# Graph attention with a mixture of 16 experts: the first expert product with its weights held fixed and loaded for each tile

### Which function is being tuned?

```python
x = x + gnn(layernorm(x), adj, a0, a1, a2, a3, bias)
x = x + ffn(layernorm(x), gate_w, gate_b, w1, w2, w3)

def gnn(h, adj, a0, a1, a2, a3, bias):
    e_k = leaky(einsum('bid,bjd->bij', h * a_k[:, 0], h))        # k = 0..3
    alpha = sigmoid(where(adj == k + 1, e_k, -max))              # adj == 0: -max
    return einsum('bij,bjd->bid', alpha, h) + bias

def ffn(x, gate_w, gate_b, w1, w2, w3):                          # E=16, D=128, HIDDEN=256
    probs = softmax(x @ gate_w + gate_b)
    top_probs, top_idx = top_k(probs, 2); top_probs /= sum(top_probs)
    dispatch = sum(one_hot(top_idx) * top_probs)
    hidden = silu(x @ w1[e]) * (x @ w2[e])                       # for each expert e
    return sum over e of dispatch[e] * (hidden @ w3[e])
```

### What was edited?

In a tile's first product the expert's weights are now the stationary operand, in four blocks of 128 columns, and the tile's transposed rows are the moving one. The hidden values then come out already transposed, so the two transposes between the products and their part of the copy by ScalarE are gone, and the pipeline of a tile is a step shorter. The weights of this product are no longer kept in SBUF: for each tile 256 KB of them are loaded from DRAM into a ring of eight buffers, and SyncE reads the tile's expert for it. The adjacency arrives with its axes exchanged, so its transposes, the copy of them and their waits are gone. `x`, `adj`, `w1`, `w2`, `w3` and the output are laid out on the host so that each partition's data is contiguous, and the rows of `expert_rows` are numbered so that a partition's eight rows of a group are contiguous.

```diff
...
 NEW = TPG + E - 1
 LAST = TILES - (TPG * (GROUPS - 1) - (E - 1))
 LIST = TILES + LAST
-DEPTH = 4
+DEPTH = 3
+HRING = 4
+WRING = 8
 
 
 
...
 
 
         xall = sb("xall", [P, G * D])
-        w12 = sb("w12", [P, E * 2 * HID])
+        wt = [sb(f"wt{r}", [P, 2 * HID]) for r in range(WRING)]
         w3s = sb("w3s", [P, E * 2 * D])
         adji = [sb(f"adji{b}", [P, GB * P], I32) for b in range(2)]
         adjb = sb("adjb", [P, GB * P], BF16)
...
             sp.dma_start(gw[:, :], gate_w).then_inc(s_small, 16)
             load_x(1, 1)
             load_adj(1, 1)
-            w12v = w12[:, :].rearrange("p (e w h) -> p e w h", e=E, w=2)
             sp.wait_ge(s_x[0], 16)
             load_x(2, 0)
-            sp.dma_start(w12v[:, :, 0, :], w1.rearrange("e d h -> d e h")).then_inc(s_w, 16)
-            sp.dma_start(w12v[:, :, 1, :], w2.rearrange("e d h -> d e h")).then_inc(s_w, 16)
-            sp.dma_start(w3s[:, :].rearrange("p (e c o) -> p e c o", e=E, c=2),
-                         w3.rearrange("e (c p) o -> p e c o", c=2)).then_inc(s_w, 16)
+            sp.dma_start(w3s[:, :], w3d).then_inc(s_w, 16)
 
             sp.wait_ge(s_pad0, 1)
             sp.dma_start(xs[DUMMY:DUMMY + E * P, :].rearrange("(e p) r -> p e r", p=P), padx[:, :, :]).then_inc(s_dummy, 16)
...
                             sp.wait_ge(s_pads, 16 * E)
 
                     row = sp.value_load(tiles[0:1, 1, bass.ds(tile(s, c), 1)], min_val=0, max_val=XS_ROWS // P - 1)
+                    e = sp.value_load(tiles[0:1, 0, bass.ds(tile(s, c), 1)], min_val=0, max_val=E - 1)
+                    wait(sp, s_hp, tile(s, c - WRING) + 1)
+                    sp.dma_start(wt[c % WRING][:, :], w12d[bass.ds(e * P, P), :]).then_inc(s_wt[c % WRING], 16)
                     wait(sp, s_y[c % YRING], 16 * lap(s, c - RING, YRING))
                     sp.dma_start(xg[c % RING][:, :], xs[bass.ds(row * P, P), :]).then_inc(s_xg[c % RING], 16)
                 if step == "F" and isinstance(s, int):
...
                            allow_small_or_imprecise_dtypes=True).then_inc(s_c, 1)
             nc.gpsimd.memset(one17[:, :], 1.0).then_inc(s_c, 1)
             nc.gpsimd.iota(tok[:, :].rearrange("p (u c g) -> p u c g", c=2, g=GB),
-                           pattern=[[2 * P * GB, GROUPS], [1, 2], [2 * P, GB]], base=0, channel_multiplier=2).then_inc(s_c, 1)
+                           pattern=[[2 * P * GB, GROUPS], [1, 2], [2, GB]], base=0, channel_multiplier=2 * GB).then_inc(s_c, 1)
             nc.gpsimd.iota(padi[:, :], pattern=[[P, E]], base=2 * TOKENS, channel_multiplier=1).then_inc(s_c, 1)
             nc.gpsimd.iota(padi2[:, :], pattern=[[P, E]], base=2 * TOKENS + E * P, channel_multiplier=1).then_inc(s_c, 1)
             pool.wait_ge(s_c, 14)
...
                     wait(pe, s_x1, u - 1)
                     for g in range(GB):
                         last = nc.tensor.transpose(bT[:, g * P:(g + 1) * P], hN[b][:, g * D:(g + 1) * D], ident[:, :])
-                    last.then_inc(s_th, 1)
-
-                    wait(pe, s_adjb, u + 1)
-                    wait(pe, s_adjT, u)
-                    wait(pe, s_rt, u * RT - (3 * RT - 1))
-                    for g in range(GB):
-                        last = nc.tensor.transpose(adjTp[:, g * P:(g + 1) * P], adjb[:, g * P:(g + 1) * P], identb[:, :])
                     last.then_inc(s_th, 1)
                 if step in ("E01", "E23"):
 
...
 
             def slot_f(s, b, c):
                 u = s * 2 + b
-                x_, h_, t_, o_ = c, c - 1, c - 3, c - DEPTH
+                x_, h_, o_ = c, c - 1, c - DEPTH
                 if (c + TPG * LAG) % (2 * TPG) == 0:
                     held.clear()
                 if isinstance(s, int) and tile(s, c) == 0:
-                    pe.wait_ge(s_w, 48)
-
-                if has(s, x_) or has(s, t_):
+                    pe.wait_ge(s_w, 16)
+
+                if has(s, x_):
                     if (c + TPG * LAG) % TPG == 0 and not (isinstance(s, int) and u - 4 > GROUPS):
 
                         wait(pe, s_list, u - 4)
 
-                    wait(pe, s_xh, tile(s, c))
-                    last = None
-                    if has(s, x_):
-                        wait(pe, s_xg[x_ % RING], 16 * lap(s, x_, RING))
-                        last = nc.tensor.transpose(bXH[:, 0:P], xg[x_ % RING][:, 0:D], ident[:, :])
-                    if has(s, t_):
-                        wait(pe, s_hid, tile(s, t_) + 1)
-                        for h in range(2):
-                            last = nc.tensor.transpose(bXH[:, (1 + h) * P:(2 + h) * P], hid[t_ % 2][:, h * P:(h + 1) * P], ident[:, :])
-                    last.then_inc(s_tp, 1)
+                    wait(pe, s_xT, tile(s, x_))
+                    wait(pe, s_xg[x_ % RING], 16 * lap(s, x_, RING))
+                    nc.tensor.transpose(bX[:, 0:P], xg[x_ % RING][:, 0:D], ident[:, :]).then_inc(s_tp, 1)
                 if has(s, h_):
-                    e = expert(s, h_)
-
-
-                    wait(pe, s_xh, tile(s, h_) + 1)
+
+                    wait(pe, s_wt[h_ % WRING], 16 * lap(s, h_, WRING))
+                    wait(pe, s_xT, tile(s, h_) + 1)
                     wait(pe, s_hid, tile(s, h_) - 1)
-                    nc.tensor.matmul(bH[h_ % 2][:, :], xh[h_ % 2][:, 0:P], w12[:, bass.ds(e * (2 * HID), 2 * HID)],
-                                     start=True, stop=True).then_inc(s_hp, 1)
+                    for j in range(4):
+                        last = nc.tensor.matmul(bH[h_ % 2][:, j * P:(j + 1) * P], wt[h_ % WRING][:, j * P:(j + 1) * P],
+                                                xT[h_ % 2][:, :], start=True, stop=True)
+                    last.then_inc(s_hp, 1)
                 e = expert(s, o_) if has(s, o_) else None
-                if has(s, x_) and (c + TPG * LAG) % (2 * TPG) != 2 * TPG - 1:
-
-                    expert(s, x_)
+                if has(s, o_ + 1) and (c + TPG * LAG) % (2 * TPG) != 2 * TPG - 1:
+
+                    expert(s, o_ + 1)
                 if has(s, o_):
 
-                    wait(pe, s_xh, tile(s, c))
+                    wait(pe, s_hid, tile(s, o_) + 1)
                     wait(pe, s_yo, tile(s, o_))
                     for h in range(2):
-                        last = nc.tensor.matmul(bO[:, 0:D], xh[(c - 1) % 2][:, (1 + h) * P:(2 + h) * P],
+                        last = nc.tensor.matmul(bO[:, 0:D], hid[o_ % HRING][:, h * P:(h + 1) * P],
                                                 w3s[:, bass.ds(e * (2 * D) + h * D, D)], start=(h == 0), stop=(h == 1))
                     last.then_inc(s_o, 1)
 
...
                 u = s * 2 + b
                 if step == "EVA":
 
-                    wait(act, s_th, u * 2 + 2)
-                    wait(act, s_mask, u)
-                    nc.scalar.activation(adjT[:, :], adjTp[:, :], ACT.Copy).then_inc(s_adjT, 1)
-
+                    wait(act, s_th, u + 1)
                     wait(act, s_e, u * GB)
                     scaled(0)
                 if step == "EVB":
...
 
 
                     act.wait_ge(s_adj[b], s * 16 + 16)
-                    wait(act, s_th, u * 2)
+                    wait(act, s_mask, u)
                     nc.scalar.activation(adjb[:, :], adji[b][:, :], ACT.Copy).then_inc(s_adjb, 1)
                 if step == "H2T":
                     wait(act, s_t2, u + 1)
                     wait(act, s_lg, u)
                     nc.scalar.activation(h2T[:, :], bT[:, :], ACT.Copy).then_inc(s_h2T, 1)
                 if step == "F":
-                    x_, h_, t_, o_ = c, c - 1, c - 3, c - DEPTH
-                    if has(s, x_) or has(s, t_):
-                        lo = 0 if has(s, x_) else P
-                        hi = 3 * P if has(s, t_) else P
-                        wait(act, s_tp, tile(s, c) + 1)
-
-                        wait(act, s_hp, tile(s, c) - 1 if has(s, c - 2) else 0)
-                        wait(act, s_o, tile(s, c) - 4)
-                        nc.scalar.activation(xh[c % 2][:, lo:hi], bXH[:, lo:hi], ACT.Copy).then_inc(s_xh, 1)
+                    x_, h_, o_ = c, c - 1, c - DEPTH
+                    if has(s, x_):
+                        wait(act, s_tp, tile(s, x_) + 1)
+
+                        wait(act, s_hp, tile(s, x_) - 1)
+                        nc.scalar.activation(xT[x_ % 2][:, :], bX[:, 0:P], ACT.Copy).then_inc(s_xT, 1)
                     if has(s, h_):
                         wait(act, s_hp, tile(s, h_) + 1)
                         wait(act, s_hid, tile(s, h_) - 1)
...
                     if has(s, h_):
                         wait(dve, s_sl, tile(s, h_) + 1)
 
-                        wait(dve, s_tp, tile(s, h_) + 2)
-                        v.tensor_tensor(hid[h_ % 2][:, :], sl[h_ % 2][:, :], bH[h_ % 2][:, HID:2 * HID], ALU.mult).then_inc(s_hid, 1)
+                        wait(dve, s_o, tile(s, h_) - (HRING - 1))
+                        v.tensor_tensor(hid[h_ % HRING][:, :], sl[h_ % 2][:, :], bH[h_ % 2][:, HID:2 * HID], ALU.mult).then_inc(s_hid, 1)
```

(58 more changed lines are left out.)

### What did one profiled run look like?

How to read it: one execution, slowest core, us unless ns; L and a number is a source line. 1 busy time by engine, 2 the same in 40 slices (tenths; PEclk the granted TensorE clock), 3 DMA queues, 4 the chain that set the end, 5 groups by cost and what they waited for, 6 DMA issues and landing times.

```text
span 887.7 us, 23413 instructions
## 1 busy us (share of the span) xinstructions
PE 748.1 (84%) x4551; PEld 508.1 (57%) x4584; DVE 583.3 (66%) x2980; ACT 591.0 (67%) x1458; POOL 559.7 (63%) x596
## 2 busy tenths in 40 slices
PE   5677769999998999999999999999998895099930
PEld 4565636666665666666666666666665674066620
DVE  5477767777776777777777777777767442045635
ACT  4375558778786878787878787877776564056720
POOL 2004454777767777777777777777777777745640
PEclk9999969999999999999999999999999998589975
DMA  8702232333323333333333333332222222189959
GB/s 258 209 25 64 68 83 79 98 97 98 97 92 95 95 98 95 96 97 96 95 95 98 95 95 95 98 96 85 77 74 76 78 80 70 51 253 308 321 182 325
DMA packets 132290, 104.09 MB, mean 117 GB/s; under 512 B 16016, under 2 KB 122512, under 8 KB 132224
## 3 DMA queue, kind: packets, MB, share of 16 engines
q1 hardware_dynamic: 97952, 59.06, 24.5%
q0 software_dynamic: 17376, 35.90, 11.1%
q10 hardware_dynamic: 16896, 8.39, 3.2%
HBM read 57.97 MB, written 45.32 MB: 116 GB/s over the span
## 4 chain that ended last, share of the span: by engine, by line
PE 46%; issue 15%; POOL 12%; DMA 10%; ACT 10%; DVE 3%; SPq 2%; ACTq 0%; DVEq 0%; POOLq 0%
PE bH L605 15%; PE bO L616 8%; PE bE L508 8%; POOL dispatched L458 5%; DMA dispatched<-hx,slot 5%; POOL expert_rows L473 5%; PE bXH L597 4%; PE bT L519 3%; PE bXH L593 3%; ACT hx L650 2%; ACT sc L645 2%; DMA dispatched<-padx 2%; PE bR L535 2%; DVE sel_lk L883 2%; PE bT L527 2%
## 5 line engine op out<-in xcount | busy, mean ns | idle before, releaser
L473 POOL DMA_INDIRECT expert_rows<-yo,xg x271 | 267.8, 988 | 128.1 <-issue 70.8
L458 POOL DMA_INDIRECT dispatched<-hx,slot x256 | 253.9, 992 | 109.9 <-issue 89.9
L605 PE MATMUL bH<-w,xh 128*128 x542 | 282.9, 604 | 0.1
L616 PEld LDWEIGHTS bO<-w3s,xh 128*128 128x128 f32 x1084 | 161.2, 192 | 146.5 <-issue 144.1
L1042 DVE TENSOR_TENSOR hid<-sl,bH 128x256 f32<-128x256 f32 x271 | 113.6, 419 | 136.8 <-ACT sl L724 128.3
L720 ACT ACTIVATE xh<-bXH 128x384 f32<-128x384 f32 (+1 forms) x274 | 136.2, 497 | 73.4 <-PE bXH L597 65.4
L616 PE MATMUL bO<-w3s,xh 128*128 x1084 | 169.4, 279 | 5.6 <-issue 3.4
L883 DVE COPY_PREDICATED sel_lk<-mask,bE 128x256 f32<-128x256 uint16 x256 | 113.1, 442 | 57.3 <-PE bE L508 37.9
L508 PE MATMUL bE<-sc,hT 128*128 128x512 f32 x256 | 127.4, 621 | 19.1 <-ACT hT L668 14.7
L724 ACT ACTIVATE sl<-bH 128x256 f32<-128x256 f32 x271 | 108.0, 399 | 41.2 <-PE bH L605 39.1
L728 ACT ACTIVATE yo<-bO,xg 128x128 f32<-128x128 f32 x271 | 104.2, 385 | 15.3 <-PE bO L616 8.4
(11 more groups left out here) (112 smaller groups left out, 954.2 us busy)
## 6 DMA issues: line engine op xcount, KB each, us to landing
xg<-dispatched SPq DMA_DIRECT2D x271, 65.0 KB
xall<-in_x SPq DMA_DIRECT2D x32, 256.0 KB
adji<-in_adj SPq DMA_DIRECT2D x32, 256.0 KB
sc<-expert_rows SPq DMA_DIRECT2D x16, 512.0 KB, 5.1
out_x<-xall ACTq DMA_DIRECT2D x32, 256.0 KB, 4.9
expert_rows<-yo,xg POOLq DMA_INDIRECT x271
w<-in_L_ffn_w SPq DMA_DIRECT2D x2, 2048.0 KB, 14.6
dispatched<-hx,slot POOLq DMA_INDIRECT x256
```

What stands on the lines that cost most here:

```text
L458: nc.gpsimd.indirect_dma_start(out=xs[:, :], out_offset=bass.IndirectOffsetOnAxis(ap=slot[b][:, n:n + 1], axis=0), in_=hx[b][:, n * ROW:(n ...
L473: nc.gpsimd.indirect_dma_start(out=y[:, :], out_offset=bass.IndirectOffsetOnAxis(ap=xg[o % RING][:, D:D + 1].bitcast(U32), axis=0), in_=yo ...
L605: nc.tensor.matmul(bH[h_ % 2][:, :], xh[h_ % 2][:, 0:P], w12[:, bass.ds(e * (2 * HID), 2 * HID)], start=True, stop=True).then_inc(s_hp, 1)
L616: last = nc.tensor.matmul(bO[:, 0:D], xh[(c - 1) % 2][:, (1 + h) * P:(2 + h) * P], w3s[:, bass.ds(e * (2 * D) + h * D, D)], start=(h == 0) ...
```

### How long did it take before?

| | before |
|---|---|
| time, median of 3 runs | 888.65 us (888.34 to 889.52) |
| the profiled execution, its time / its span | 889.5 us / 887.7 us |
| busy: PE / PEld | 748.1 us (84%) / 508.1 us (57%) |
| busy: DVE / ACT / POOL | 583.3 us (66%) / 591.0 us (67%) / 559.7 us (63%) |
| mean granted TensorE clock | 0.942 |
| DMA | 104.09 MB, mean 117 GB/s, 132290 packets |

### What was predicted before the run?

The prediction took TensorE to set the steady pace, with GpSimd little over 1 us a group behind. Its terms, -17 us steady, -12 us start and +16 us end, summed to -13 us: 875 us, between 850 and 898.

### Did it help?

The edit cost 9.3% of the run time.

| | before | after |
|---|---|---|
| time, median | 889.09 us (888.34 to 890.66, 4 runs) | 970.96 us (969.39 to 975.88, 4 runs) |
| ratio to before | | 1.0928, 95% interval 1.0885 to 1.0971 |
| profiled span | 887.7 us | 968.3 us |
| first tile load issued | 120.6 us | 112.8 us |
| last pad scatter starts | 772.6 us | 818.1 us |

The kernel became slower by 82 us. The table splits the 80.6 us between the two spans: the start gives 7.8 us, the long middle costs 53.3 us, the end costs 35.1 us.

What follows compares the result with a forecast made beforehand.

Steps and rivals of the forecast that it cites:

- TensorE thus gains about 2 us a group; GpSimd lets through 0.7 us of it, -17 us: Steady stretch: TensorE sets the pace, GpSimd stands close behind; about 0.7 us a group over some 24 groups, -17 us.
- an estimate of 1.2 us: First product per tile: eight short matmuls would take 1.2 us, against 1.03 us before.
- The floor of 20.3 us a group: GpSimd in the steady stretch: 16 scatters a group at 1.23 us each, with its memset, about 20.3 us.
- At the start, -12 us: Start: loads of w1 and w2, 4.2 MB, leave it; 18 us of transfer, of which -12 us counted.
- The end pays, +16 us: 31 us for the weights' bytes less 15 us given back: After the pad scatters: weight loads for about 39 tiles cost 31 us, perhaps 15 us comes back, +16 us.
- the term of 31 us for the bytes: End: weights of 39 tiles, 10.2 MB, need 31 us at 324 GB/s.
- the 15 us given back: End: longer packets for row loads and stores, and TensorE's gain, return perhaps 15 us.
- The strongest way to a slower kernel: the stream delays the scatters' landing, and the end pays in full, 908 us: Steady stretch gains nothing, end pays 31 us in full: 908 us; slower by over 0.2% had chance 0.26.

### Why was the prediction wrong?

The prediction said 875 us (850 to 898), 13 us faster; measured were 971 us, 82 us slower. The main cause is that SyncE, which starts the loads, could no longer keep up with the second, register-addressed load of each tile. The prediction added up three terms, a gain of 17 us in the steady stretch, of 12 us at the start, and a loss of 16 us at the end. Below, the middle is the time from the first load of a tile's rows to the last scatter of padding rows, and the end is what follows.

**The main cause, which no term held: SyncE.** For each of the 271 tiles the change gives SyncE a second read of a register from memory, the instructions that go with it, a wait, and a load with a register address. Its loop body grows from 122 to 225 instructions. It then needs mostly 2.2 to 2.7 us for a tile, and 8 tiles, with two more loads, must fit into a group of about 22 us. Two runs show it, one from each side. The changed kernel without one VectorE wait took 961.3 us; when SyncE also loaded the weights from a fixed address and did not read the expert, with every byte still moved, it took 893.2 us (below, "SyncE eased" means this kernel). The kernel before with SyncE's work for one more load a tile, at 16 KB a load, took 959.0 us and not 891.0 us. That is 68 us each way, of which a part in the second run is due to its small loads: they cost SyncE 0.2 us more each than loads of 256 KB. With 16 KB a tile in the changed kernel too, easing SyncE gave 32 us (930.3 to 898.2 us), so the 68 us are SyncE's work together with the bytes that run beside it. Which of the two instructions costs more, the register read or the register address, was not separated; nor was a load from one fixed block of DRAM compared with an equally cheap load from changing blocks. The VectorE wait was worth another 10 us (below), and the two edits together bring the changed kernel back from 971.0 to 893.2 us. The prediction looked for the bound among engines that have a busy row. SyncE has none; its slack before, 308.7 us of waits for tile lists, which the change cut to 71.7 us, shows only in its waits.

The Trainium skill says in DMA: Bandwidth & Descriptors, under "Latency and other measured facts", that a `tensor_load` costs at least about 600 ns. The trace is in keeping with that: behind the pad scatters SyncE started a weight load 2.34 us after the one before (873.29 and 875.63 us; 2.18 us at the least), and with the register read and the register address both taken away 1.49 us after (796.82 and 798.31 us), 0.7 to 0.85 us less for the two together; the read alone was not measured. The same page, under "Issuing engines are not separate DMA queues", holds the time that a sequencer (the part of an engine that reads its instructions and starts its DMAs) needs to start a DMA to be usually small beside the DMA. Here the measurement decides otherwise: with every byte moved, taking work off SyncE gave 68 us, and with SyncE eased, taking 65 MB away gave nothing.

**"TensorE thus gains about 2 us a group; GpSimd lets through 0.7 us of it, -17 us."** The size of the products was right: 1.16 us a tile against an estimate of 1.2 us, and in the kernel with SyncE eased 120.0/110 = 1.09 us. TensorE did become freer: with SyncE eased it was busy 273.1 us from 300 to 600 us, and 290.0 us in the kernel before. The step that failed is that this lets the group run faster. With SyncE eased the middle took 654.6 us (705.3 us in the changed kernel), before 652.0 us, so even 0.7 us a group didn't come through. GpSimd's scatters kept their pitch (219 in 219.4 us busy and 52.2 us of issue gaps, 1.24 us each), and its idle time beyond these gaps stayed too: in 300 us, 31.0 + 42.3 - 52.2 = 21.1 us, before 34.2 + 42.5 - 55.5 = 21.2 us. The floor of 20.3 us a group that the prediction worked out from busy time and gaps left these waits out. ScalarE's wait for the scatters to land grew, to 43.9 us in 300 us, before 25.3 us: the chain from GpSimd's last scatter of a group over its landing and the rows `hx` to GpSimd again looks like what holds the group at 21.8 us. That was read from the traces and no run tested it.

**"At the start, -12 us."** Right in kind, too large: the first tile load came 7.8 us earlier, and the stretch from 20 to 40 us, where VectorE was busy 7.5 us before, had it at 12.4 us.

**"The end pays, +16 us: 31 us for the weights' bytes less 15 us given back."** The end paid 35.1 us, near the full 31 us, which would have looked like a proof. It isn't. With a sixteenth of the bytes of each tile the end took 150.9 us, no less than in the changed kernel (150.2 us); with all bytes and SyncE eased it took 123.9 us, and 128.0 us with a sixteenth of them. So the term of 31 us for the bytes had no counterpart in these runs; what the end pays is SyncE's time. After the last pad scatter SyncE needed 65.3 us until the last row load was issued before the change, 107.4 us after it, and 76.8 us eased. These 11.5 us more than before cover the 8.8 us by which the end is still longer then; that is read from the traces, and no run tested it. Of the 15 us given back, the rows show the part of the stores: from 780 to 840 us the queue of the output's stores had a share of 20.9% for 3.76 MB before, and 15.3% for 3.41 MB with SyncE eased and a sixteenth of the weights. The queue of the loads shows no such gain, 67.6% for 12.02 MB and 59.4% for 9.98 MB.

**"The strongest way to a slower kernel: the stream delays the scatters' landing, and the end pays in full, 908 us."** Right was only that the bytes can cost time in the steady stretch. ScalarE's single waits for the scatters did grow, from at most 2.6 us to at most 5.7 us. But with SyncE eased they come to 43.9 us of 300 with all bytes and to 44.4 us with a sixteenth of them, so there the bytes don't make them. The bytes mattered only while SyncE was full: there 65 MB less gave 31 us (961.3 to 930.3 us), with SyncE eased nothing (893.2 and 898.2 us). SyncE itself waits for the scatters ahead of a group's loads, 37.9 us with all bytes and 6.0 us with a sixteenth; that this is how the bytes cost their 31 us is likely and not shown.

**What the prediction did not see either: VectorE's loop.** The added wait, with its register arithmetic, made its loop body 366 instructions long in place of 351, and at each of the eight turns between the nine passes VectorE stood still for 3.2 to 3.9 us. Without the wait these gaps and 39 of 52 packets of one of the instruction queues were gone, and the kernel took 961.3 us and not 971.0 us. The Trainium skill says in Runtime: NRT & Kernel Launch, under "Instruction fetch mechanics", that a taken branch whose target isn't held on the engine must wait for a DMA to bring it; these gaps, at the loop's turns and nowhere else from 120 to 800 us, agree.

### What carries over to other kernels?

Before a change gives a sequencer more to issue per tile, take its time per tile from the starts of its DMA instructions, and its slack from its waits: an engine that only issues has no busy row. Here one register read and one register address in each tile were worth 68 us beside the full stream, while 65 MB of traffic were worth 31 us with SyncE full and nothing with SyncE eased. When the computing engines are all less busy after a change than before, look at who issues.

To separate the issue of a stream from its bytes, run both, and the two together: the same bytes from a fixed address, and the same instructions with few bytes. Check that the small load takes the issuing engine no longer than the large one; here it took 0.2 us longer. A measured number that equals the predicted cost of one mechanism does not show that mechanism.

### What did the runs show of the hardware?

- SyncE spends about 1.1 us on a tile with one register read and one load (in the kernel before two such loads span 1.43 us at 778.34 us), about 1.5 to 1.64 us with a second load from a fixed address, and 2.2 to 2.8 us when that load has a register address from a second register read; of each load only 0.33 us is in a row of the profile.
- A second load of 8 partitions, 16 KB, took SyncE 0.2 us longer than one of 128 partitions, 256 KB. The least times from tile to tile in the end were 2.38 against 2.18 us with the register address, 1.67 against 1.47 us with a fixed address, and 2.42 against 2.21 us in the kernel before with the load added.
- Loop bodies of 350 and 351 instructions of VectorE ran without gaps at their turns; one of 366 had a gap of 3.2 to 3.9 us at each of eight turns. With a sixteenth of the weight bytes the gaps were 3.0 to 4.0 us, so it isn't DMA load that makes them long.
- The output's stores in longer contiguous runs per partition took less DMA time for a MB: 4.5% of share against 5.6% in 60 us of the end.
